# Four message buffers instead of two in the edge stage of a graph network, and no work for three tiles without edges

### What is the reference?

```python
edge_emb = edge_attr @ W_edge + b_edge
msg = jax.nn.relu(node_feats[src] + edge_emb)
aggr = jax.ops.segment_sum(msg, dst, num_segments=N)
h = (1.0 + eps) * node_feats + aggr
h = gelu(layer_norm(h @ W1 + b1, g1, be1))      # then W2, M1, M2: the MLP part
```

### What does the change do?

The message buffers become four, at an address inside `w3_upper`, where the last eight chunks of the MLP's weights are written after the edge stage; the buffer of whole messages lies in the second of the four. ScalarE waits for the scatter of four tiles earlier. All loops over tiles end at tile 156 in place of tile 159, and the last window closes there. The counts for the general path, which these inputs don't take, are adapted.

```diff
 def closes(j, r, s):
     if isinstance(j, int) and 2 * j + s == NT - 1:
-        return r == 2 * EPW - 1
+        return r == (RT - 1) % (2 * EPW)
     return r == EPW * (s + 1) + MARGIN - 1
+
+def tiles_of(j):
+    return range((RT - 1) % (2 * EPW) + 1 if isinstance(j, int) and j == NT // 2 - 1 else 2 * EPW)
...
-        messages = at(X_AT + 4096, "messages", [P, 2, 2, D], F32R)
-        message_whole = at(X_AT + 4096 + 4096, "message_whole", [P, D])
+        messages = at(ADJ_AT + 6 * MAT, "messages", [P, 4, 2, D], F32R)
+        message_whole = at(ADJ_AT + 6 * MAT + 4096, "message_whole", [P, D])
...
-            for t in range(ET):
+            for t in range(RT):
                 need(g, edge_z_ready, t - 7)
                 g.indirect_dma_start(gathered(t), ...)
...
             def edges_hi(j):
-                for r in range(2 * EPW):
+                for r in tiles_of(j):
                     t = 2 * EPW * j + r
                     need(a, edge_z_ready, t + 1)
-                    need(a, message_summed, t - 1)
-                    to = message_whole[:] if whole(r) else messages[:, r % 2, 0]
+                    need(a, message_summed, t - 3)
+                    to = message_whole[:] if whole(r) else messages[:, r % 4, 0]
...
             def edges_lo(j):
-                for r in range(2 * EPW):
+                for r in tiles_of(j):
                     ...
                     if not (isinstance(j, int) and t == 0) and not whole(r - 1):
-                        message_lo(t - 1, (r + 1) % 2, (r + 3) % 4)
+                        message_lo(t - 1, (r + 3) % 4)
...
             def scatter(j):
-                for r in range(2 * EPW):
+                for r in tiles_of(j):
                     t = 2 * EPW * j + r
-                    if not (isinstance(j, int) and t + AHEAD >= ET):
+                    if not (isinstance(j, int) and t + AHEAD >= RT):
                         embed_at(j, r + AHEAD)
...
-                            nc.tensor.matmul(psum_bank[4 + w % 2], onehot_dst_r[:, r % 8, i], messages[:, r % 2, 0], start=first, stop=False)
+                            nc.tensor.matmul(psum_bank[4 + w % 2], onehot_dst_r[:, r % 8, i], messages[:, r % 4, 0], start=first, stop=False)
```

More of the change, by code:

```diff
@@ L342, in build @@
         B_MLP1 = NT
-        GEN_T, GEN_U, GEN_M = ET, ET - 1, sum(not whole(t) for t in range(ET))
+        GEN_T, GEN_U, GEN_M = RT, RT - 1, sum(not whole(t) for t in range(RT))
         GEN_W = NT
@@ L1516, in w3_lo, with message_lo @@
                                         flat(w3_upper[:, bass.ds(q, 1)]).bitcast(F32), ALU.subtract).then_inc(weights_split, 1)
-            def message_lo(t, b, bank):
+            def message_lo(t, at):
                 need(v, message_hi, t + 1)
-                nc.vector.scalar_tensor_tensor(messages[:, b, 1], psum_bank[bank], 0.0, messages[:, b, 0].bitcast(F32), ALU.max,
+                nc.vector.scalar_tensor_tensor(messages[:, at, 1], psum_bank[at], 0.0, messages[:, at, 0].bitcast(F32), ALU.max,
                                                ALU.subtract).then_inc(message_ready, 1)
@@ L1543, in edges_lo @@
                     if not (isinstance(j, int) and t == 0) and not whole(r - 1):
-                        message_lo(t - 1, (r + 1) % 2, (r + 3) % 4)
-                    if r % 4 == 3 and not (isinstance(j, int) and t + 1 >= ET):
+                        message_lo(t - 1, (r + 3) % 4)
+                    if r % 4 == 3 and not (isinstance(j, int) and t + 1 >= RT):
                         dst_onehots(j, r + 1)
@@ L1550, in _ @@
             window_loop(v, edges_lo)
-            message_lo(ET - 1, 1, 3)
+            message_lo(RT - 1, (RT - 1) % 4)
             v.wait_ge(edge_window_copied, NT)
@@ L1972, in scatter @@
                         else:
-                            nc.tensor.matmul(psum_bank[4 + w % 2], onehot_dst_r[:, r % 8, i], messages[:, r % 2, 0], start=first, stop=False)
-                            last = nc.tensor.matmul(psum_bank[4 + w % 2], onehot_dst_r[:, r % 8, i], messages[:, r % 2, 1], start=False,
+                            nc.tensor.matmul(psum_bank[4 + w % 2], onehot_dst_r[:, r % 8, i], messages[:, r % 4, 0], start=first, stop=False)
+                            last = nc.tensor.matmul(psum_bank[4 + w % 2], onehot_dst_r[:, r % 8, i], messages[:, r % 4, 1], start=False,
                                                     stop=final)
```

### Where does the old version spend its time?

The page is one execution under the profiler, slowest core; times in us unless marked ns, Lnnn a source line. Parts: engine busy times, 40 slices in busy tenths (PEclk is TensorE's granted clock), DMA queues, the critical chain, the costliest instruction groups (busy, mean ns, idle before and its releaser), DMA issues.

```text
span 1569.4 us, 19700 instructions
## 1 busy us (share of the span) xinstructions
PE 1465.5 (93%) x6718; PEld 1156.2 (74%) x6718; DVE 885.9 (56%) x1461; ACT 499.8 (32%) x852; POOL 388.2 (25%) x529
## 2 busy tenths in 40 slices
PE   6989999999999999999999999769999988999995
PEld 4668787887887887878878788646666657878884
DVE  7676513234234333333355737668989965996654
ACT  7760312122122122122232311135555533232220
POOL 1001000100101000012100202378888852442111
PEclk9999899999999999999999999979999999999997
DMA  2011212114114113135432201168777762100111
GB/s 110 1 68 41 81 54 81 53 47 154 53 47 160 47 47 114 40 125 217 183 126 56 52 7 54 49 218 252 246 248 252 242 179 76 41 28 27 41 41 47
DMA packets 52366, 157.16 MB, mean 100 GB/s; under 512 B 7888, under 2 KB 8400, under 8 KB 49488
## 3 DMA queue, kind: packets, MB, share of 16 engines
q1 hardware_dynamic: 33104, 93.41, 17.5%
q0 software_dynamic: 19200, 62.93, 12.1%
HBM read 124.86 MB, written 31.46 MB: 100 GB/s over the span
## 4 chain that ended last, share of the span: by engine, by line
PE 75%; DVE 11%; issue 4%; POOL 3%; ACT 3%; DMA 3%; DVEq 0%; ACTq 0%; SPq 0%; POOLq 0%
PE banks L1849 14%; PE banks L1851 14%; PE banks L1850 14%; PE banks L1914 11%; PE banks L1837 3%; PE banks L1801 3%; PE banks L1947 3%; PE banks L1973 2%; PE banks L1712 1%; POOL gathered_more L740 1%; PE banks L1974 1%; PE banks L1970 1%; DVE banks L1542 1%; PE banks L1867 1%; PE banks L2041 1%
## 5 line engine op out<-in xcount | busy, mean ns | idle before, releaser
L1849 PE MATMUL banks<-w_first,x_agg_split 128*128 128x512 f32 x400 | 161.6, 404 | 4.5 <-DVE x_agg_split L1462 2.5
L1851 PE MATMUL banks<-w_first,x_agg_split 128*128 128x512 f32 x400 | 157.7, 394 | 0.0
L1850 PE MATMUL banks<-w_first,x_agg_split 128*128 128x512 f32 x400 | 157.5, 394 | 0.0
L696 POOL DMA_DIRECT2D g_spill<-g_out x40 | 21.9, 547 | 494.9 <-DVE r_out L1345 464.2
L1849 PE MATMUL banks<-w_hi,split 128*128 128x512 f32 x320 | 132.2, 413 | 11.0 <-DVE split L1586 5.9
L1849 PE MATMUL banks<-w_second,h_transposed 128*128 128x512 f32 x320 | 125.7, 393 | 6.9 <-DVE h_transposed L1334 6.9
L1851 PE MATMUL banks<-w_hi,split 128*128 128x512 f32 x320 | 127.6, 399 | 0.0
L1850 PE MATMUL banks<-w_lo,split 128*128 128x512 f32 x320 | 127.0, 397 | 0.0
L1851 PE MATMUL banks<-w_second,h_transposed 128*128 128x512 f32 x320 | 125.5, 392 | 0.0
L1850 PE MATMUL banks<-w_second,h_transposed 128*128 128x512 f32 x320 | 125.3, 392 | 0.0
L1340 DVE TENSOR_TENSOR h_nodes<-banks,bias_first 128x512 f32<-128x512 f32 x40 | 27.6, 691 | 145.4 <-PE banks L1851 137.2
(11 more groups left out here) (241 smaller groups left out, 3259.6 us busy)
## 6 DMA issues: line engine op xcount, KB each, us to landing
w_stage<-in_w_dram SPq DMA_DIRECT2D x8, 2048.0 KB, 8.0
g_spill<-g_out POOLq DMA_DIRECT2D x40, 256.0 KB, 2.3
r_spill<-r_out POOLq DMA_DIRECT2D x40, 256.0 KB, 2.6
g_raw<-g_spill SPq DMA_DIRECT2D x8, 1280.0 KB, 8.5
r_ring<-r_spill SPq DMA_DIRECT2D x40, 256.0 KB, 2.7
edge_attr_raw<-in_edge_attr_dram SPq DMA_DIRECT2D x40, 256.0 KB, 2.7
w_raw<-in_w_dram SPq DMA_DIRECT2D x32, 256.0 KB, 4.0
x_for_residual<-x_spill SPq DMA_DIRECT2D x20, 256.0 KB, 2.6
```

The source lines that it names most:

```text
L1849: nc.tensor.matmul(out, xh[:, c], wh[:, k, :], start=start and k == 0, stop=False)
L1850: nc.tensor.matmul(out, xh[:, c], wl[:, k, :], start=False, stop=False)
L1851: last = nc.tensor.matmul(out, xl[:, c], wh[:, k, :], start=False, stop=stop and k == KT - 1)
```

### How long did it take before?

| what | before |
|---|---|
| median of 3 runs | 1569.6 us (1568.18 to 1573.66) |
| profiled execution: its own time | 1571.08 us |
| profiled execution: span | 1569.4 us |
| PE busy | 1465.5 us (93%) |
| VectorE busy | 885.9 us (56%) |
| ScalarE busy | 499.8 us (32%) |
| GpSimd busy | 388.2 us (25%) |

### Did it help?

Faster: a run takes 0.51% less time than it did.

The changed kernel takes 1561.93 us in the median of 15 runs (1554.51 to 1565.08), the kernel before 1569.22 us in 15 runs taken beside them (1564.57 to 1573.66). The ratio is 0.9949, 95% interval 0.9935 to 0.9963: 8.0 us less, between 5.8 and 10.2.

The account below looks back on a forecast made before the run. The prediction took GpSimd to set the edge stage's pace, with the loop of ScalarE, VectorE and PE hardly behind. Buffers 0.6 us and skipped tiles 4.7 us gave 1569.6 - 5.3 = 1564.3 us, within 1560.0 to 1567.5 us.

Parts of the forecast that it names:

- GpSimd sets the pace, so the buffers bring little: Edge stage, about 1030 to 1286 us: GpSimd's gathers and attribute splits set the pace; work taken from VectorE worth about 0.2 us.
- two-buffer loop: Edge stage: ScalarE, VectorE and PE, tied together by two message buffers, run level with GpSimd, hardly behind it.
- The 0.6 us counted for the buffers: Edge stage: gain from four message buffers, 0.2 us for each of some six windows, 1.3 us at most, 0.6 us counted.
- The waits come back as waits for gathered rows: Edge stage: PE's 24 removed waits on VectorE's messages, 15.0 us in all, mostly return as waits for gathered rows.
- The three tiles count in full, 4.7 us: End of edge stage: the landing of the last skipped tile's gather ends it, so skipping moves all that follows by 4.7 us.
- 0.6 us for an addition that would no longer stand ahead of the last split: End of edge stage: without tile 157's addition ahead of tile 156's split on VectorE, about 0.6 us more than 4.1 us.
- The strongest way to the other side, gathers crowded by engines that run ahead: Edge stage: freed engines lengthen each of 157 gathers by 0.06 us, 9.4 us in all, ending at 1573.7 us; slower: chance 0.05.

### Why was the prediction right?

The prediction was 1564.3 us (1560.0 to 1567.5), 5.3 us less than before, faster by over 0.3% the likeliest. Measured were 1561.93 us, 8.0 us less by the ratio (0.9949, 0.9935 to 0.9963). The main cause is the skipping of the three tiles without edges: with the skip alone the kernel took 0.9954 (0.9933 to 0.9974) of the time before, with the four buffers alone 1.0006 (0.999 to 1.0022).

**GpSimd sets the pace, so the buffers bring little: right in what follows from it, but not for the kernel before in the middle of the stage.** The prediction read it from two stretches of 16 tiles that took 24.77 and 24.99 us although VectorE had more to do in one of them. That shows two limits close together and not which of them holds. In the middle (tiles 64 to 128) it was the two-buffer loop: with GpSimd's attribute split cut from 512 to 32 columns (the low part of most edge attributes is then left out), 16 tiles still took 25.0 us there. GpSimd holds the kernel with four buffers: with the same cut it fell to 0.9844 of the time before, and 16 tiles in the middle from 25.5 us on the mean to 23.7. So the buffers had 0.2 us per 16 tiles to win before they met GpSimd, as the prediction allowed. With them the time from the gather of tile 0 to that of tile 156 stayed at 244 to 245 us (243.5 to 245.2 with two), with or without the skip. The 0.6 us counted for the buffers were not found; the interval of the buffers alone runs from 1.6 us less to 3.5 us more.

**The two-buffer loop runs level with GpSimd: right.** The same cut of GpSimd's work brought the two-buffer kernel only to 0.9962, and in the middle of the stage its rate did not change (VectorE 45.63 us busy of 50, 45.73 before the cut). Nearly all that it gained, 5.4 of 6.1 us, lay in the first 64 tiles. Both limits had to go before the middle moved: with both gone, and the tiles skipped, the kernel took 24.5 us less than before.

**The waits come back as waits for gathered rows: right, and more sharply than said.** On VectorE, 15.3 us of waits of the splits for ScalarE's messages became at most 0.8 us, and the waits of the additions for gathered rows rose from 5.6 to 19.4 us in the same 200 us.

**The three tiles count in full, 4.7 us: right in the mechanism, a little small.** The prediction took 4.1 us from the rows of the last two scatters and 0.6 us for an addition that would no longer stand ahead of the last split. The traces show 5.2 us: from the gather of tile 156 to the last scatter matmul 11.99 us before, 6.78 us after, and 6.76 us with the skip alone. The 4.1 us stand in the rows as they were; the 0.6 us came out as 1.1, since tile 156's own last scatter matmul started 7.85 us after its gather before. That this 0.5 us too little and the 0.6 us too much for the buffers nearly cancel in the sum is luck. With only the three gathers left out it was 10.58 us, with only the other engines' work left out 10.91 us, so the two overlapped, and each hid the other's cost.

**What stays open.** The measured 8.0 us (5.8 to 10.2) are more than the 5.2 us that the stage shows. Part of the rest goes with PE's granted clock, whose mean over the span was taken in each run. Of 45 runs of the kernel before, taken beside the experiments, the 13 at 0.972 took 1568.7 to 1572.2 us and the 6 at 0.978 took 1563.8 to 1564.5. The changed kernel took 1559.6 to 1565.0 us in its 6 runs at 0.973 and 1557.6 in the one at 0.978. A straight line through these 45 runs and the 15 of the changed kernel, an estimate, gives 1.0 us for each 0.001 of clock and puts the changed kernel 6.2 us (5.4 to 6.9) below the one before at equal clock. One line through the runs of all these kernels puts the kernel with the skip alone 5.4 us below (4.5 to 6.3) and that with the buffers alone 0.5 us above (0.3 below to 1.3 above). So at equal clock the skip alone agrees with the 5.2 us of the stage's end, and at most some 1 us of the full change stays without a cause. Whether the change itself brings runs with a higher clock, or these runs happened to get it, was not tried.

The profiled pair shows places where the clock differs. The pair is 6.1 us apart, and 1.75 us of it lie after the last scatter, in work that the change does not touch. There the stretch between the last two groups of eight transposes took 11.2 us before,

```profile
1532.60:1543.80 11.20, 8.25 (x33) 6.39 (x32) 6.06 (x11) 2.04 (x2) 1.48 (x4) 0.85 0.17 49
```

and 9.6 us after:

```profile
1527.00:1536.60 9.60, 6.65 (x34) 5.26 (x32) 5.54 (x9) 2.04 (x2) 0.74 (x2) 1.00 0.08 29
```

The column after the five busy times is PE's granted clock: 0.85, a mix of 2.4 and 1.2 GHz, against a full 1.00. PE had paused for 2.95 us in both. In the other runs this stretch took about 9.6 or about 11 us, and not in step with the skip: 9.6 us also where all 160 tiles were worked and only three gathers left out. From the last of these groups to the end it was the other way round, 25.6 us before and 26.6 after.

**The strongest way to the other side, gathers crowded by engines that run ahead: seen, but smaller.** The prediction priced it at 0.06 us per gather, 9.4 us. In the trace after, 14 gathers of 1040 to 1250 us took over 1 us, 4.2 us more together than at 0.95 us each; before there were two, with 0.14 us. The cost shows in the middle of the stage: from the gather of tile 32 to that of tile 128 the two traces with four buffers took 152.5 and 152.9 us, four traces with two buffers 150.8 to 151.4. Outside the middle they were faster by about as much, and the buffers alone were not measurably slower.

### What carries over to other kernels?

Where two limits lie at one height, taking one away may change nothing that can be measured, and it can still be worth doing: here four buffers gave 1.0006 alone, but with GpSimd relieved as well 157 tiles took 223.3 us with them and 237.3 us without. That a limit hides behind another is read from a stretch in which one of them has less to do, as in the last part of this stage, where VectorE had no weights to split and 16 tiles took 24.8 us in place of 25.0. Which of the two sets the pace can't be read from it: in the middle of this stage it was the loop, and GpSimd only once the buffers had loosened it, as the runs with less GpSimd work showed. The padding at the end of this stage cost 5.2 us, and it had to be taken out of all engines at once: left in GpSimd alone, or in the others alone, it still held the end by 4.1 or 3.8 us.

### What did the runs show of the hardware?

A gather that GpSimd starts while VectorE runs a subtraction of two SBUF operands is lengthened as if it waited for the end of that subtraction. Both engines' timeline of the kernel after shows it:

```profile
1119.24 0.95 POOL L745 DMA_INDIRECT gathered<-x_table,src_index  x1 [0.30 <-DVE banks L1547]
1120.38 0.68 DVE L1520 TENSOR_TENSOR w_lo<-w_raw,w_hi  x1
1120.50 1.38 POOL L745 DMA_INDIRECT gathered<-x_table,src_index  x1 [0.30 <-issue]
```

The weight split runs from 1120.38 to 1121.06; the gather that starts at 1120.50 ends at 1121.88, 0.82 us after the split. All 14 gathers over 1 us between 1040 and 1250 us of the trace after start inside such a split and end 0.81 to 0.83 us after it. Four that start in the last 0.1 us of a split, and one that starts 0.03 us after its split, keep 0.94 to 0.95 us. Where the split starts inside a running gather, that gather keeps its 0.95 us, as in this piece of both engines' timeline of the kernel before:

```profile
1122.13 0.95 POOL L740 DMA_INDIRECT gathered<-x_table,src_index  x1 [0.30 <-issue]
1122.52 0.68 DVE L1515 TENSOR_TENSOR w_lo<-w_raw,w_hi  x1
```

The additions of gathered rows, with one operand in PSUM, lengthened no gather. The Trainium skill, page "SBUF — State Buffer", section "Who interferes with whom", says that a VectorE instruction with two SBUF inputs contends with a GpSimd instruction that reads SBUF, and its section "Summary: rules for kernel authors" that the one that issues second blocks until the first is done. The trace agrees where the gather is second (1.38 us in place of 0.95), if issuing a gather counts as such a read, which no run here shows by itself. Where VectorE is second, no run here shows that it waits: in the trace after, the 14 splits that start inside a gather keep their 0.68 us.
